# When the clearing of a DRAM scratch buffer is issued in a fused attention and mixture-of-experts kernel

## The chip, the cores and the metric

The kernel runs on one core of a Trainium2 chip. The metric is the device time of one execution in microseconds. Engines: TensorE (PE), VectorE (DVE), ScalarE (ACT), GpSimd (POOL) and SyncE (SP), which here only issues DMAs. DMAs are issued from SP's queue, and some from POOL's; both use the same 16 DMA engines.

## The reference

One transformer layer on x of 8 x 256 x 256, in float32:

```
x = x + attention(layernorm(x))   # 16 heads of 128, rotary positions, causal softmax
x = x + moe(layernorm(x))         # 2048 tokens, 8 experts of 176, the top 2 of a softmax gate,
                                  # and a shared expert of 352
```

## The kernel before

Work is ordered by hand. Each engine has its own program, and semaphores join them. Attention goes over 8 sequences (`b`), each over 16 heads (`h`); a float32 product is made of three matmuls on a high and a low part (`three`, L623). In every head ACT writes the high part of roped q and k (L1378), POOL adds the two halves of the rotation (`rope_sum`, L467) and subtracts the high part for the low one (`low`, L1581), and TensorE waits for that low part ahead of the scores two heads on (`scores`, L656).

Beside attention, three other jobs run in the same heads.

Weights of the experts: 30 "kept" pieces, five in each of sequences 1 to 6, at heads 0, 2, 4, 8 and 10. SP loads a piece into `stage` (`piece_in`, L501), ACT and POOL split it, and SP stores both parts in DRAM (`keep`, L533), once POOL's low part is there.

Routing, in sequences 1 to 7 for the tokens of the sequence before: their normalised rows are transposed and stored (`store_turned`, L1650, head 5), the gate is computed, and at heads 12 to 15 POOL scatters the rows to their experts' places in the DRAM buffer `rows_by_expert` with four indirect DMAs (`send`, L1700): two for the first choice, two for the second. Between them `second_place` (L1692, head 14) writes the second choice's target rows into the same tile, so it waits until the first two have landed:

```
def second_place(n):
    pool.wait_ge(scattered, 64 * n - 32)
```

At head 1 of the next sequence POOL waits for all four. The last sequence's scatters have buffers of their own.

Clearing: `rows_by_expert` must be filled with zero rows and spare result addresses ahead of the scatters into it. `clear(k, half)` (L493) does that for 256 rows of each of four experts, 1028 KB from DRAM to DRAM in rows of 1028 bytes; `k` goes to 8, where only 128 rows are left (514 KB). There are 18 of these. Each waits on SP until the one before has landed. Two stand ahead of the loop over kept pieces, the other 16 in it, and one more DMA (L548) fills the tail of the buffer when all have landed. POOL's `address` at head 12 of sequence b waits until 2b of them have landed.

SP is one queue in order: what stands behind a waiting clear waits as well. The kept pieces of sequence b are k = 5(b-1) to 5(b-1)+4, so `k % 5` is the piece's number within its sequence.

Of the kernel before, what the change touches and what calls it, by code (L numbers as in the profile page):

```python
# [54 lines left out]
def build(nc, x, wq, wk, wv, wo, gate_w, w1, w3, w2, sw1, sw3, sw2, cos_t, sin_t, mask_t, ident_t,  # L55
          order_t, base_t, own_t, route_t, plan_t, zero_t, out):
    ctx = ExitStack()
    with ctx:
# [379 lines left out]
        for n, (loads, _) in enumerate(pieces):  # L438
            total[slot_of(n)] += 16 * len(loads)
            staged_count.append(total[slot_of(n)])  # L440
# [31 lines left out]
        def _(sp):  # L472
# [13 lines left out]
            def clear(k, half):  # L486


                wait(sp, cleared, 16 * len(cleared_parts))
                rows, some = slice(k * S, min((k + 1) * S, REGION)), slice(half * E // 2, (half + 1) * E // 2)  # L490
                here = xs_d[0:E * REGION, :].rearrange("(e r) d -> e r d", e=E)[some, rows, :]
                zero = zero_t[0:E * S, :].rearrange("(e r) d -> e r d", e=E)[some]
                sp.dma_start(here, zero[:, 0:rows.stop - rows.start, :]).then_inc(cleared, 16)  # L493
                cleared_parts.append((k, half))

            def piece_in(n):
                m = user_before(n)
                if m is not None:
                    sp.wait_ge(w_lo[lo_by(m)], lo_count(m + 1, lo_by(m)))
                for view, src in pieces[n][0]:  # L500
                    sp.dma_start(view(stage[:, slot_of(n), :]), src).then_inc(staged[slot_of(n)], 16)  # L501
# [27 lines left out]
            def keep(k):  # L529

                sp.wait_ge(w_lo[1], lo_count(NATT + k + 1, 1))
                for part, there in kept_at[k]:
                    sp.dma_start(there, part).then_inc(kept[k % 2], 16)  # L533

            parts_left = [(k, half) for k in range(B + 1) for half in range(2)]
# [4 lines left out]
            for k in range(NK):  # L540
                keep(k)
                if k + 1 < NK:
                    piece_in(NATT + k + 1)
                if 1 <= k % 5 <= 3 and parts_left:
                    clear(*parts_left.pop(0))
            assert not parts_left
            sp.wait_ge(cleared, 16 * len(cleared_parts))
# [412 lines left out]
        def _(dve):  # L960
            def split_lo(n):
                _, seen = pieces[n]
                dve.wait_ge(w_hi, n + 1)
                for view, hi, lo in seen:
                    op = nc.vector.tensor_tensor(lo, view(stage[:, slot_of(n), :]), hi, ALU.subtract)  # L965
                op.then_inc(w_lo[0], 1)
# [392 lines left out]
        def _(act):  # L1359
            def split_hi(n):  # L1360
                _, seen = pieces[n]
                if n == NATT:
                    wait_pieces(act, NATT)
                if n >= NATT + 2:
                    act.wait_ge(kept[n % 2], kept_count(n - NATT - 2))
                act.wait_ge(staged[slot_of(n)], staged_count[n])
                for view, hi, lo in seen:
                    op = nc.scalar.copy(hi, view(stage[:, slot_of(n), :]))  # L1368
                op.then_inc(w_hi, 1)
# [427 lines left out]
```

## Time and profile before

| | us |
|---|---|
| median of 3 runs (762.46 to 763.0) | 762.76 |
| the profiled execution | 762.46 |
| its span | 760.6 |
| TensorE busy | 721.2 |
| VectorE busy | 645.4 |
| ScalarE busy | 529.0 |
| GpSimd busy | 493.8 |

The span runs from the first to the last instruction of the profiled execution. Busy time is that of an engine's own work; issuing a DMA from SP is not counted. Sequence 1 begins at about 107 us, and a sequence takes about 72 us. A DMA's landing time counts from the start of the instruction that issues it.

### The profile page before, as it was taken

How to read it: one execution, taken by the hardware profiler on the slowest of the kernel's cores; microseconds unless marked ns; L12 is line 12 of the kernel's file. 1: busy time of each engine (PE TensorE's matmuls, PEld its weight loads, DVE VectorE, ACT ScalarE, POOL GpSimd, SP SyncE). 2: the span in 40 equal slices, each digit the busy share in tenths (PEclk: the TensorE clock that was granted, in tenths of full speed). 3: DMA queues.
4: the chain of work that ended last, by engine and by line, in shares of the span. 5: the costliest groups of instructions: out<-in, count | busy, mean ns of one | idle time of the engine just before them, and what ended most of it. 6: DMA issues, size and time to landing. Idle time of an engine off the chain costs nothing.

```text
span 760.6 us, 16176 instructions
## 1 busy us (share of the span) xinstructions
PE 721.2 (95%) x5403; PEld 685.3 (90%) x5403; DVE 645.4 (85%) x1831; ACT 529.0 (70%) x1661; POOL 493.8 (65%) x512
## 2 busy tenths in 40 slices
PE   4899999999999999999999999999999797999994
PEld 4788999999999999999999999999999797999983
DVE  5898889988998989898989988898889465787858
ACT  4788777777777777777777777777677732566641
POOL 4878567777778777877777777777757312344410
PEclk9999999999999999999999999999999999999997
DMA  6554203321322143123302331312444602244455
GB/s 203 142 162 146 101 27 112 115 103 35 123 106 93 37 136 130 64 67 129 138 24 100 115 100 44 101 34 92 174 174 160 243 16 92 83 126 133 153 177 205
DMA packets 49338, 85.85 MB, mean 113 GB/s; under 512 B 8424, under 2 KB 40008, under 8 KB 47656
## 3 DMA queue, kind: packets, MB, share of 16 engines
q1 hardware_dynamic: 45208, 73.39, 28.6%
q0 software_dynamic: 4048, 11.42, 4.2%
q8 instruction: 44, 0.72, 0.4%
q14 instruction: 38, 0.31, 0.1%
HBM read 60.07 MB, written 44.59 MB: 138 GB/s over the span
## 4 chain that ended last, share of the span: by engine, by line
PE 80%; DVE 8%; ACT 4%; POOL 2%; issue 2%; DMA 2%; SPq 1%; DVEq 0%; POOLq 0%; ACTq 0%
PE bank L623 61%; PE bank L663 5%; PE bank L656 3%; PE bank L672 3%; DVE work L998 2%; PE bank L844 1%; PE bank L863 1%; PE bank L875 1%; PE bank L873 1%; DVE work L991 1%; ACT work L1385 1%; PE bank L772 1%; POOL work L467 1%; DVE w_lo L965 1%; ACT w_hi L1368 1%
## 5 line engine op out<-in xcount | busy, mean ns | idle before, releaser
L1581 POOL TENSOR_TENSOR qkt_lo<-work,qkt_hi 128x512 fp32r<-128x512 f32 x128 | 166.0, 1297 | 84.3 <-ACT qkt_hi L1378 84.3
L467 POOL TENSOR_TENSOR work<-work 128x512 f32<-128x512 f32 x127 | 165.3, 1302 | 47.5 <-DVE work L998 44.3
L998 DVE TENSOR_TENSOR work<-bank,sinn 64x512 f32<-64x512 f32 x256 | 176.2, 688 | 3.4
L623 PE MATMUL bank<-xnt_hi,w_lo 128*128 128x256 f32 x512 | 146.3, 286 | 2.8 <-POOL w_lo L1645 2.1
L1378 ACT CAST qkt_hi<-work 128x512 fp32r<-128x512 f32 x128 | 79.6, 622 | 96.2 <-POOL work L467 94.5
L623 PE MATMUL bank<-xnt_hi,w_hi 128*128 128x256 f32 x512 | 145.8, 285 | 0.0
L623 PE MATMUL bank<-xnt_lo,w_hi 128*128 128x256 f32 x512 | 145.8, 285 | 0.0
L1385 ACT ACTIVATE work<-work,bias 128x128 f32<-128x128 f32 (+1 forms) x256 | 112.7, 441 | 0.0
L991 DVE TENSOR_TENSOR work<-bank,cosn 128x512 f32<-128x512 f32 x128 | 88.0, 688 | 19.4 <-PE bank L623 18.9
L623 PEld LDWEIGHTS bank<-xnt_hi,w_lo 128*128 128x128 f32 x512 | 98.8, 193 | 3.6 <-DVE xnt_lo L1029 3.6
L623 PEld LDWEIGHTS bank<-xnt_hi,w_hi 128*128 128x128 f32 x512 | 99.2, 194 | 0.0
L623 PEld LDWEIGHTS bank<-xnt_lo,w_hi 128*128 128x128 f32 x512 | 99.2, 194 | 0.0
L623 PE MATMUL bank<-w_hi,att_lo 128*128 128x256 f32 x256 | 82.7, 323 | 0.2 <-DVE att_lo L1024 0.2
L623 PE MATMUL bank<-w_hi,xnt_hi 128*128 128x512 f32 (+1 forms) x256 | 82.1, 362 | 0.0
L1007 DVE CUSTOM_DVE_ANT_0 work<-bank,mask 128x128 f32<-128x128 f32 (+1 forms) x256 | 78.7, 345 | 1.1 <-PE bank L623 1.1
L623 PE MATMUL bank<-w_hi,xnt_lo 128*128 128x512 f32 (+1 forms) x192 | 72.6, 378 | 4.2 <-DVE xnt_lo L1161 2.9
L1707 POOL DMA_INDIRECT results_by_token<-v_late,stage x39 | 37.5, 962 | 58.9 <-DVE v_late L1201 58.9
L1024 DVE TENSOR_TENSOR att_lo<-bank,att_hi 128x256 fp32r<-128x256 f32 x128 | 54.1, 422 | 22.2 <-ACT att_hi L1418 19.5
L623 PE MATMUL bank<-w_lo,att_hi 128*128 128x256 f32 x256 | 72.2, 282 | 0.0
L623 PE MATMUL bank<-w_hi,att_hi 128*128 128x256 f32 x256 | 72.0, 281 | 0.0
L1019 DVE TENSOR_TENSOR pt_lo<-bank,pt_hi 128x256 fp32r<-128x256 f32 x128 | 53.4, 417 | 13.6 <-ACT pt_hi L1403 12.6
L663 PE MATMUL bank<-ident,work 128*128 128x128 f32 x384 | 63.1, 272 | 0.7 <-ACT work L1391 0.6
(163 smaller groups left out, 2124.5 us busy)
## 6 DMA issues: line engine op xcount, KB each, us to landing
rows_by_expert<-in_zero_t SPq DMA_DIRECT2D x17, 1028.0 KB
weights_split<-stage SPq DMA_DIRECT2D x40, 176.0 KB, 1.9
w_lo<-weights_split SPq DMA_DIRECT2D x4, 1408.0 KB, 9.4
stage<-rows_by_expert SPq DMA_DIRECT2D x39, 128.5 KB, 2.1
w_lo<-results_by_token SPq DMA_DIRECT2D x16, 256.0 KB, 5.2
w_hi<-weights_split SPq DMA_DIRECT2D x2, 1536.0 KB, 6.4
stage<-in_L_ffn_w SPq DMA_DIRECT2D x32, 88.0 KB, 2.1
weights_split<-stage SPq DMA_DIRECT2D x20, 128.0 KB, 1.8
```

Source lines behind the costliest of these rows:

```text
L467: eng.tensor_tensor(roped[:, a], rope_cos[:, a], rope_sin[:, a], ALU.add).then_inc(rope_add, 1)
L623: mm = pe.matmul(out, lhs[a], rhs[b], start=start and n == 0, stop=stop and n == 2, skip_group_check=more)
L663: mm = pe.transpose(p_t[:, k, :], prob[h % 2][:, k * P:(k + 1) * P], ident[:, :])
L991: nc.vector.tensor_tensor(rope_cos[:, a], p_qk[a][:, :, :], c, ALU.mult)
L998: op = nc.vector.tensor_tensor(rope_sin[lo:lo + 64, a], p_qk[a][hi:hi + 64, :, :], sn, ALU.mult)
L1007: nc.vector.tensor_tensor_reduce(prob[a][:, cols], p_s[a][:, t, keys], mask[:, m], -SCALE, BIG, ALU.add, ALU.min, bias[:, a, t:t + 1]).the ...
L1019: nc.vector.tensor_tensor(pts[1][:, :, :], p_t[:, 0:2, :], pts[0][:, :, :], ALU.subtract).then_inc(pt_lo, 1)
L1024: nc.vector.tensor_tensor(att[a][1][:, :], p_o[:, a, :], att[a][0][:, :], ALU.subtract).then_inc(o_lo, 1)
L1378: nc.scalar.copy(qkt[a][0][:, :, :], roped[:, a]).then_inc(qkt_hi, 1)
L1385: nc.scalar.activation(prob[a][:, c], prob[a][:, c], ACT.Exp, bias=bias[:, a, t:t + 1], scale=-1.0, accum_out=rsum[:, a, t:t + 1]).then_in ...
L1581: nc.gpsimd.tensor_tensor(qkt[a][1][:, :, :], roped[:, a], qkt[a][0][:, :, :], ALU.subtract).then_inc(qkt_lo, 1)
L1707: nc.gpsimd.indirect_dma_start(out=res_d, out_offset=bass.IndirectOffsetOnAxis(ap=x_slot[j % ESLOTS][:, D:RW].bitcast(I32), axis=0), in_=y ...
```

## The change

The condition under which a clear is issued behind a kept piece is another: before, behind pieces 1, 2 and 3 of each five, now behind pieces 2, 3 and 4.

```diff
                 if k + 1 < NK:
                     piece_in(NATT + k + 1)
-                if 1 <= k % 5 <= 3 and parts_left:
+                if k % 5 >= 2 and parts_left:
                     clear(*parts_left.pop(0))
```

## Rows read from the trace of the kernel before

**Rows 1.** The page: busy us, share of the span and instructions by engine.
```profile
PE 721.2 (95%) x5403; PEld 685.3 (90%) x5403; DVE 645.4 (85%) x1831; ACT 529.0 (70%) x1661; POOL 493.8 (65%) x512
```
**Rows 2.** By stretch: PE, PEld, DVE, ACT, POOL busy, PEclk, DMA, GB/s. Then TensorE's waits.
```profile
112.00:184.00 72.00, 72.00 (x567) 69.35 (x566) 65.28 (x187) 54.72 (x177) 55.72 (x59) 1.00 0.27 96
...
PE bank L623 <- DVE xnt_lo L1029: 0.5, 1, 0.5
```
**Rows 3.** Timeline of SP, 60 to 560 us: start, duration, line (L493 a clear).
```profile
122.81 0.63 SPq L493 DMA_DIRECT2D rows_by_expert<-in_zero_t  x1
...
136.66 0.64 SPq L493 DMA_DIRECT2D rows_by_expert<-in_zero_t  x1
...
149.58 0.95 SPq L501 DMA_DIRECT2D stage<-in_L_ffn_sw  x2
150.97 0.65 SPq L493 DMA_DIRECT2D rows_by_expert<-in_zero_t  x1
...
224.30 0.64 SPq L493 DMA_DIRECT2D rows_by_expert<-in_zero_t  x1
...
440.23 0.64 SPq L493 DMA_DIRECT2D rows_by_expert<-in_zero_t  x1
...
522.52 0.57 SPq L548 DMA_DIRECT2D rows_by_expert<-in_zero_t  x1
```
**Rows 4.** Timelines of POOL and PE at head 14, sequences 1, 2 and 5.
```profile
166.37 0.99 POOL L1700 DMA_INDIRECT rows_by_expert<-xn,slot  x1 [0.15 <-issue]
166.75 0.39 PE L656 MATMUL bank<-work 128*128 128x128 f32 x2
...
168.98 0.19 POOL L1692 TENSOR_SCALAR xn<-own 128x2 int32<-128x2 f32 x1 [0.28 <-DMA rows_by_expert<-xn,slot]
169.43 1.30 POOL L1581 TENSOR_TENSOR qkt_lo<-work,qkt_hi 128x512 fp32r<-128x512 f32 x1 [0.26 <-ACT qkt_hi L1378]
170.88 0.98 POOL L1700 DMA_INDIRECT rows_by_expert<-xn,slot  x1
171.09 0.39 PE L656 MATMUL bank<-work 128*128 128x128 f32 x2
...
238.13 0.99 POOL L1700 DMA_INDIRECT rows_by_expert<-xn,slot  x1 [0.16 <-issue]
...
454.71 0.99 POOL L1700 DMA_INDIRECT rows_by_expert<-xn,slot  x1
457.80 0.19 POOL L1692 TENSOR_SCALAR xn<-own 128x2 int32<-128x2 f32 x1 [0.76 <-DMA rows_by_expert<-xn,slot]
```
**Rows 5.** DMAs issued at 161.8, 233.5, 522.6, 535.3, 536.2, 128.9, 561.6: last, landing us.
```profile
rows_by_expert<-xn,slot POOLq DMA_INDIRECT x1, 4.2
...
rows_by_expert<-xn,slot POOLq DMA_INDIRECT x1, 5.9
...
rows_by_expert<-xn,slot POOLq DMA_INDIRECT x1, 5.5
...
w_lo<-weights_split SPq DMA_DIRECT2D x1, 1408.0 KB, 10.7
...
rows_by_expert<-xn,slot POOLq DMA_INDIRECT x1, 8.1
...
rows_transposed<-xt POOLq DMA_DIRECT2D x1, 256.0 KB, 8.2
...
rows_transposed<-xt POOLq DMA_DIRECT2D x1, 256.0 KB, 2.4
```
**Rows 6.** Busy time by stretch, columns as in rows 2: a clear with little else.
```profile
198.00:202.00 4.00, 4.00 (x35) 3.87 (x33) 3.75 (x12) 3.76 (x12) 3.05 (x4) 1.00 0.24 99
200.00:201.00 1.00, 1.00 (x9) 0.87 (x7) 0.99 (x4) 1.00 (x5) 1.00 (x2) 1.00 0.08 33
```
**Rows 7.** DMA queues, 155 to 182 us: packets, MB, share; POOL's queue, four scatters.
```profile
q0 software_dynamic: 192, 0.53, 5.5%
```
**Rows 8.** Busy time by stretch after TensorE's idle time around 640 us, columns as above.
```profile
643.00:649.00 6.00, 5.49 (x21) 4.95 (x21) 1.94 (x5) 1.17 (x4) 0.00 (x0) 0.50 0.38 112
```

## The prediction

> **What bounds the kernel now.** I read the page first: TensorE is busy 721.2 us, 95% of the span [rows 1]. Then the busy time by stretch: in the whole of sequence 1 (112 to 184 us) TensorE is busy for all 72.00 us at full clock, while GpSimd has 55.72 us [rows 2]. The only wait of a matmul between 112 and 560 us is 0.5 us long [rows 2]. So in the sequences around the change every microsecond that TensorE waits is a microsecond of the kernel, and nothing taken from another engine or from a queue can shorten it. The question is what TensorE nearly waits for. The GpSimd row of head 14 answers that: in each sequence b of 1 to 7, `second_place` (L1692) waits until the first two scatters (`send`, L1700) have landed, and all GpSimd work queues behind it, the lows of q and k that TensorE needs for its scores too.
>
> **What the change moves.** The count of clears stays: two ahead of the loop, 16 in it, the last a half one as the first of the last pair is. Issued bytes and instructions are the same, so that part costs 0. In each sequence of five kept pieces the clears went behind pieces 1, 2, 3 and now go behind 2, 3, 4, that is one piece later. Before, in sequence 1, they were issued at 122.81, 136.66 and 150.97 us; the second was held up until the first had landed, 13.85 us [rows 3].
>
> Afterwards the first goes behind piece 2. The clear that waited until 136.66 now was ready behind that piece, so the new first one starts ahead of 136.66 and has landed by 136.66 + 13.85 = 150.51; the loads behind piece 3 are issued until 149.58 + 0.95 = 150.53 us [rows 3]. The second starts there, 0.4 us earlier than the clear that stands there now. The third is ready two heads later, but must wait on SyncE for the second. Queued behind it on SyncE stands the next sequence's first piece alone, which waits for GpSimd's split in that sequence, so the wait itself costs 0. What changes is which transfer is in flight at heads 12 to 15: now none after the second clear, afterwards a whole 1028 KB clear.
>
> When does that third clear start? Chained clears take 13.85 us, but the second one shares its time with piece 4's stores and the first scatter. The first scatter of sequence 1, sent at 161.8, takes 4.2 us [rows 5] and lands at 166.0; undisturbed, it is 2.6 at most from the second scatter's start to the instruction that waited for it (166.37 to 168.98 [rows 4]). I read this as the end of the clear of 150.97, plus up to 0.5 us. So a second clear lasts about 14.6 us, and the third starts at 150.53 + 14.6 = 165.2 us. The second scatter starts at 166.37 [rows 4], 1.2 us later. Sequences 3 and 4 repeat this order. In sequence 2 it is 224.30 + 14.6 = 238.9 against 238.13 [rows 3, 4]: the scatter goes first. In sequence 5 piece 4 has fewer parts to store; with 14.3 it is 440.23 + 14.3 = 454.5 against 454.71 [rows 3, 4], 0.2 us ahead, and that third clear is a half one. Sequence 6 has one clear, at head 4 instead of 2, and its tail clear (L548) stays at 522.52; the sixth and seventh cost 0.
>
> **What a clear in flight does to a scatter.** With little else in flight, DMA engines are busy 0.24 of 16 at 99 GB/s (198 to 202 us) [rows 6]. That is four engines, all the time: the clear goes to four of the sixteen, one for each of its four experts. Records come in steps of 33 KB (one in 200 to 201 us, [rows 6]), which are 32 rows of 1028 bytes; at 99/4 = 24.8 GB/s such a piece holds an engine for 1.33 us. A scatter makes 192 packets in four sends [rows 7], 48 each, or three on each of 16 engines. If an engine takes pieces of the two queues in turn, the scatter waits for two to three pieces, 2.7 to 4.0 us. The rows that come nearest: the scatter at 522.63, just behind the tail clear of 522.52, landed in 5.5, and the first scatter of sequence 2 (233.5), under its third clear, in 5.9 [rows 5]: 2.9 and 3.3 late. I take a landing after 5.8, 3.2 late. The low end is the 4.2 of a scatter that meets only a clear's tail, 1.6 late; the high end is the whole clear, below.
>
> The Trainium skill (DMA: Bandwidth & Descriptors, section on queues, rings and completion order) says that each DMA engine goes round its queues and changes only between whole packets. By this rule the sum is the one I make; by the rows of the transposed store alone, weighed below as the first rival, it would be some 25 us more.
>
> **The sum.** In sequence 1 the second scatter would land at 166.37 + 5.8 = 172.2 instead of 168.98 us, when L1692 starts now [rows 4]. Of the 3.2 us two pieces are free: the next low (L1581) waits until 169.43 for ScalarE anyway, 0.25 us, and ends at 170.73, 0.36 before TensorE's scores at 171.09 [rows 4]. That leaves 2.6 us of TensorE stall. The spare time then is gone for heads 14 and 15, where a head with a scatter takes GpSimd 4.51 us (166.37 to 170.88) and TensorE 4.34 (166.75 to 171.09) [rows 4]: twice 0.17, 0.3 us more. So 2.9 us in each of sequences 1, 3 and 4, 8.7 together. In sequence 5 the scatter lands at 454.71 + 5.8 = 460.5 instead of 457.8 [rows 4]; 2.7 less a spare 0.6, with the 0.3, is 2.4. Sequence 2, where only the tail of the scatter can meet the clear, 0.5. Together 11.6 us. Gains: the transposed store (L1650) of head 5 meets no clear any more and will land in 2.4 instead of 8.2 us [rows 5], but GpSimd waits for it only at head 15: 0. Loads of pieces land sooner; ScalarE's waits for them are on no chain of TensorE's, and TensorE is full anyway: 0.
>
> The profiled execution took 762.46 us (760.6 of span and 1.9 around it), 0.3 below the median of 762.76. 762.46 + 11.6 = 774.1 us; against the median, 774.3. I predict 774.
>
> **Rivals.**
> (a) *The scatter waits for the whole clear.* For: the transposed store, issued about 6 us into a clear, took 8.2 us and landed 0.4 us behind the clear's end in sequence 1, against 2.4 with none in sequence 7 [rows 5]; the five stores under a full clear repeat this. Against: the scatter sent at 536.2, behind two loads of 1408 KB, took 8.1, while the second load took 10.7 from 535.3: it landed at 544.3, ahead of the load's 546.0 [rows 5]. And at 6 us into a clear only four or five pieces per engine were left, so taking turns ends there too. Price: in sequence 1 landing at 165.2 + 13.9 = 179.1, less 169.6, is 9.5 us; three times 28.5; sequence 5 with half a clear 4.7. TensorE's clock adds to it: after the idle stretch around 640 us the granted clock was 0.50 in 643 to 649 us [rows 8], the lower of its levels, 1.2 GHz. Six microseconds at half speed lose up to 3 each. Together 33 to 43: 796 to 806 us. Chance 0.16.
> (b) *Nothing happens, or too little to measure* (the case on the other side, not slower). Mechanism: the third clear starts after the second scatter in all sequences, as it does by my sum in sequence 2. It decides at 1 us behind the scatter's start, since descriptors take GpSimd 0.99 us. For sequence 1 the second clear would have to last 16.8 us instead of 14.6, or the scatter to be late by under 0.6 us, the spare time. Then 762.5 to 763.5. Against: the 2.9 and 3.3 us above. Chance 0.09.
> (c) *Faster*: the clear gone from heads 2 to 4 frees the loads. It could give back at most the 0.5 us that matmuls wait there. Chance 0.02 of over 0.2%.
> (d) *In between*: an engine has several pieces of the clear already under way when the scatter comes, and the delay is 5 to 7 us (5.6 late behind the big loads). 4.5 to 6.5 a sequence, 15 to 22 together: 778 to 785. Chance 0.15.
>
> **How the numbers follow.** My forecast (766 to 778) has 0.58, (d) 0.15, (a) 0.16, (b) and (c) together 0.11. The time is that of the likeliest, 774. For eight in ten I take the forecast, (d), and the low edge of (a): 764 to 796. No change here means within 0.2%, 1.5 us, what a measurement of this kernel can tell. Slower by more: 0.89; within: 0.09; faster: 0.02.
>
> **What would show it.** L1692 would stand 2.5 to 4 us later behind its second scatter in sequences 1, 3 and 4, with landings of 5 to 6.5 us and GpSimd idle before it; TensorE would show a wait for L1581 there, and its granted clock stays at 1.00. The transposed store would land in about 2.4. SyncE would show the third clear at about 165.2 us in sequence 1. Landings of 12 us and a clock of 0.50 behind the stalls would be (a); a third clear later than the second scatter would be (b), and a TensorE that goes on in spite of a late L1692 would mean that the spare time is larger than I read it.

## The result

The changed kernel takes 799.12 us (median of 4 runs, 794.67 to 802.41) against 762.88 for the kernel before: a ratio of 1.0467, with a 95% interval of 1.0413 to 1.0521. The forecast was 774, with a range up to 796. The direction and the place of the loss were right, the size was not. The profiled execution took 800.9 us, 799.1 of them span, 38.5 more than before.

### The profile page after: what moved, and what is told of

Its sections match the earlier page's. It is cut to its first block, busy times and chain, and to the rows that moved or that the text cites. A ratio compares the mean times of both kernels' runs of the same rounds, so it can differ in the third digit from the quotient of the medians.

```text
span 799.1 us, 16176 instructions
## 1 busy us (share of the span) xinstructions
PE 733.4 (92%) x5403; PEld 695.8 (87%) x5403; DVE 645.8 (81%) x1831; ACT 531.2 (66%) x1661; POOL 493.3 (62%) x512
## 4 chain that ended last, share of the span: by engine, by line
PE 53%; DVE 16%; POOL 12%; DMA 9%; issue 5%; ACT 5%; SPq 1%; POOLq 0%; DVEq 0%
PE bank L623 40%; DMA rows_by_expert<-xn,slot 6%; DVE work L998 5%; POOL work L467 5%; POOL qkt_lo L1581 4%; PE bank L663 3%; PE bank L656 2%; DVE work L991 2%; PE bank L672 2%; DVE work L1007 1%; DMA results_by_token<-v_late,stage 1%; DVE pt_lo L1019 1%; PE bank L844 1%; DVE w_lo L965 1%; ACT work L1385 1%
## 5 line engine op out<-in xcount | busy, mean ns | idle before, releaser
L1581 POOL TENSOR_TENSOR qkt_lo<-work,qkt_hi 128x512 fp32r<-128x512 f32 x128 | 165.9, 1296 | 83.1 <-ACT qkt_hi L1378 83.1
L467 POOL TENSOR_TENSOR work<-work 128x512 f32<-128x512 f32 x127 | 165.0, 1299 | 55.0 <-DVE work L998 49.1
L623 PE MATMUL bank<-xnt_hi,w_lo 128*128 128x256 f32 x512 | 149.0, 291 | 2.1 <-DVE xnt_lo L1029 2.1
L623 PE MATMUL bank<-xnt_lo,w_hi 128*128 128x256 f32 x512 | 148.4, 290 | 0.0
L623 PE MATMUL bank<-xnt_hi,w_hi 128*128 128x256 f32 x512 | 148.4, 290 | 0.0
L623 PEld LDWEIGHTS bank<-xnt_hi,w_lo 128*128 128x128 f32 x512 | 101.6, 198 | 3.0 <-DVE xnt_lo L1029 2.9
L623 PEld LDWEIGHTS bank<-xnt_hi,w_hi 128*128 128x128 f32 x512 | 102.0, 199 | 0.0
L623 PEld LDWEIGHTS bank<-xnt_lo,w_hi 128*128 128x128 f32 x512 | 101.9, 199 | 0.0
L656 PE MATMUL bank<-work 128*128 128x128 f32 x256 | 51.8, 285 | 31.2 <-POOL qkt_lo L1581 31.0
L1024 DVE TENSOR_TENSOR att_lo<-bank,att_hi 128x256 fp32r<-128x256 f32 x128 | 54.0, 422 | 18.5 <-ACT att_hi L1418 15.6
L656 PEld LDWEIGHTS bank<-work 128*128 128x128 f32 x256 | 39.3, 194 | 34.1 <-POOL qkt_lo L1581 34.0
```

Source lines behind the costliest of these rows:

```text
L467: eng.tensor_tensor(roped[:, a], rope_cos[:, a], rope_sin[:, a], ALU.add).then_inc(rope_add, 1)
L623: mm = pe.matmul(out, lhs[a], rhs[b], start=start and n == 0, stop=stop and n == 2, skip_group_check=more)
L656: pe.matmul(p_s[a][:, 0, 0:P], roped[:, a, 0, 0:P], roped[:, a, 1, 0:P], start=True, stop=True)
L1024: nc.vector.tensor_tensor(att[a][1][:, :], p_o[:, a, :], att[a][0][:, :], ALU.subtract).then_inc(o_lo, 1)
L1581: nc.gpsimd.tensor_tensor(qkt[a][1][:, :, :], roped[:, a], qkt[a][0][:, :, :], ALU.subtract).then_inc(qkt_lo, 1)
```

## The profile after

The waits of TensorE between 100 and 600 us, in total, times and longest. In the same stretch before it waited for no GpSimd low at all: there were the 0.5 us [rows 2] and 1.5 us behind 590 us, when these sequences were over.

```profile
PE bank L656 <- POOL qkt_lo L1581: 27.0, 5, 5.9
PE bank L623 <- DVE xnt_lo L1029: 0.5, 1, 0.5
```

Five waits of TensorE's scores for GpSimd's low part, one in each of sequences 1 to 5, 27.0 us together. Why GpSimd is late stands in the timelines of sequence 1, SP's first (L493 is a clear), then those of POOL and PE at head 14:

```profile
132.34 0.64 SPq L493 DMA_DIRECT2D rows_by_expert<-in_zero_t  x1
...
150.15 0.65 SPq L493 DMA_DIRECT2D rows_by_expert<-in_zero_t  x1
...
163.26 0.66 SPq L493 DMA_DIRECT2D rows_by_expert<-in_zero_t  x1
191.90 0.79 SPq L533 DMA_DIRECT2D weights_split<-stage  x2
```

```profile
165.93 0.99 POOL L1700 DMA_INDIRECT rows_by_expert<-xn,slot  x1 [0.15 <-issue]
...
175.14 0.19 POOL L1692 TENSOR_SCALAR xn<-own 128x2 int32<-128x2 f32 x1 [6.89 <-DMA rows_by_expert<-xn,slot]
175.30 1.26 POOL L1581 TENSOR_TENSOR qkt_lo<-work,qkt_hi 128x512 fp32r<-128x512 f32 x1
...
176.62 0.79 PE L656 MATMUL bank<-work 128*128 128x128 f32 x2 [5.80 <-POOL qkt_lo L1581]
```

The second scatter starts at 165.93, 2.7 us behind the third clear, and L1692 stands 6.89 us idle for it; before, 0.28 [rows 4]. Its low follows at once, and TensorE has waited 5.80 us by then. The DMA issued at 165.9, and the transposed store issued between 127 and 130 us (last, us to landing):

```profile
rows_by_expert<-xn,slot POOLq DMA_INDIRECT x1, 9.1
...
rows_transposed<-xt POOLq DMA_DIRECT2D x1, 256.0 KB, 2.9
```

The second scatter lands after 9.1 us (9.5, 9.3, 9.1 in sequences 2 to 4, and 7.9 in sequence 5, whose third clear is a half one). The store that took 8.2 [rows 5] now takes 2.9, and nothing became faster by it, as forecast. What follows the stall is seen by stretch (columns as in rows 2):

```profile
171.00:175.50 4.50, 0.00 (x0) 0.00 (x0) 0.69 (x3) 0.39 (x2) 0.36 (x2) 0.96 0.25 109
176.00:182.00 6.00, 5.38 (x22) 5.10 (x23) 1.99 (x6) 2.27 (x8) 5.08 (x6) 0.50 0.07 23
182.00:192.00 10.00, 10.00 (x81) 9.74 (x81) 8.20 (x23) 7.72 (x24) 6.03 (x6) 1.00 0.04 15
```

TensorE is idle, and for six microseconds after it the granted clock is 0.50, its level of 1.2 GHz: 22 matmuls in 6 us, against 81 in the next 10. The same level stands behind the other four waits, of 5.75, 5.95, 5.37 and 4.13 us, for about 4 to 6 us each; in some it is reached before the wait ends. So these stalls cost more than themselves. From sequence 1's first stored piece to sequence 2's it is 191.90 - 111.81 = 80.1 us now and 183.87 - 112.22 = 71.65 before: 8.4 us, 5.8 of waiting and 2.6 mostly of the slow clock. From sequence 1's to sequence 6's it is 398.5 against 360.6 us, so five sequences hold 37.9 of the 38.5 us, 27.0 of them waits for L1581 and 10.9 what follows them.

Why the scatter takes 9.1 us is seen in the DMA queues' records (q0 is POOL's queue with the scatter, q1 SP's with the clear; a record is what the profile counts as one packet; records, MB, share) in the four stretches 167.25 to 168, 168 to 170.5, 170.5 to 173.25 and 173.25 to 175 us:

```profile
q0 software_dynamic: 36, 0.10, 34.3%
...
q1 hardware_dynamic: 8, 0.26, 25.0%
...
q1 hardware_dynamic: 8, 0.26, 22.1%
q0 software_dynamic: 7, 0.03, 2.5%
...
q1 hardware_dynamic: 7, 0.23, 30.4%
q0 software_dynamic: 5, 0.00, 0.7%
```

The scatter has 48 records, three for each of 16 engines. 36, those of the twelve engines that the clear does not use, are done by 168. Then none comes for 2.5 us, while the clear's four engines work off eight of its 33 KB records. The other 12, as many as three for each of these four, come between 170.5 and 175, beside 15 of the clear's. I read two parts in the delay: some 3 us until the first of the scatter's packets on a busy engine comes up, and then turns, about one record of the clear, 1.33 us, for each packet. The forecast had the turns alone.

## The experiments

Each run is compared with the kernel before, measured beside it on the same chip: 763.61 us for the first four runs, 764.16 for the others. The waits, landings and clocks are those of one profiled execution of each.

**The third clear moved away from the scatters.**

```diff
-                if k % 5 >= 2 and parts_left:
+                if k % 5 in (0, 2, 3) and parts_left:
```

> The changed kernel, but with clears behind pieces 0, 2 and 3 of each five instead of 2, 3 and 4: the first two clears as in the changed kernel, only the third moved away from heads 12 to 15. Theory T (the whole loss comes from the third clear being in flight when the second scatter is sent, whose packets then wait their turn behind the clear's on four DMA engines): no clear in flight at head 13, landing of the second scatter about 2.6 us, time that of the kernel before, 762 to 764 us. Rival (the loss also comes from the later first and second clears, by way of stores and loads of the pieces): between 768 and 799 us.

It took 782.79 us, a ratio of 1.0239 (1.0214 to 1.0265). The landing of the second scatter is 2.5 or 2.6 us in sequences 1 to 4, and the wait at L1692 is 0.3: that loss is gone, as theory T says. But the time isn't back, so T is not the whole answer for this placement. The waits of ScalarE, 112 to 560 us at most (total, times, longest), and the load of piece 2, issued at 122.0:

```profile
ACT stage L1368 <- DMA stage<-in_L_ffn_w: 14.5, 8, 4.0
```

```profile
stage<-in_L_ffn_sw SPq DMA_DIRECT2D x1, 176.0 KB, 5.7
```

TensorE's longest group of waits (100 to 560 us), and a stretch just behind the first of them (granted clock, DMA share and GB/s last):

```profile
PE bank L772 <- DVE bias L1007: 10.2, 5, 3.6
...
132.00:136.00 4.00, 4.00 (x26) 4.00 (x25) 2.13 (x10) 2.48 (x10) 2.59 (x3) 0.67 0.51 170
```

The clear behind piece 0 (113.27 us) is still in flight when piece 2's load is issued, in the same queue behind it. It lands after 5.7 us, ScalarE wants it two heads after piece 1 and stands still, and TensorE's wait for VectorE (L772) is the end of that chain: load, ScalarE's split, softmax work of ScalarE and VectorE, TensorE. Before, ScalarE's waits for these loads were 3.8 us in all, the longest 1.4. The clock falls here too: the five waits of 1.4 to 3.6 us, each followed by eight small matmuls of 128x8, have 3 to 7 us at about 0.50 behind them. So the 22.7 us by which this span is longer than the one before are 10.2 of waiting and most of the rest slow clock. The clear has a second neighbour that it must not meet, which the forecast hadn't seen because neither of the two kernels puts it there.

**The clear on sixteen engines, in the new places.**

```diff
-                sp.dma_start(here, zero[:, 0:rows.stop - rows.start, :]).then_inc(cleared, 16)
+                sp.dma_start(here.rearrange("e r d -> r e d"),
+                             zero[:, 0:rows.stop - rows.start, :].rearrange("e r d -> r e d")).then_inc(cleared, 16)
```

> The changed kernel, with each clear's rows in another order (row outside, expert inside), so that it spreads over all 16 DMA engines instead of four; same bytes, same places in SP's queue. Theory T: 64 rows an engine last about 3 us, so a clear takes 5 to 6 us instead of 13.1, the third one starts at 160.2 us in sequence 1 and is over when the second scatter is sent at 165.9; 762 to 766 us. Rival (a scatter is slowed by any traffic into the same DRAM buffer, however it is spread): landings of the second scatter above 4 us and a time above 770 us.

768.94 us, 1.006 (1.0038 to 1.0082): 30 of the 36 us are back. The clear takes all DMA engines for a short time (busy time by stretch, share and GB/s last):

```profile
135.00:138.00 3.00, 3.00 (x25) 2.87 (x24) 2.97 (x11) 1.93 (x6) 1.99 (x2) 1.00 1.08 265
```

A share of 1.08 at 265 GB/s stands against 0.24 at 99 [rows 6]. The third clear starts at 160.42 us, and now the first scatter (161.52) meets it and lands after 7.8, at 169.3. The second, sent at 166.13, has it ahead in POOL's queue and lands at 169.9; over the five sequences it takes 3.7 to 4.6 us, and L1692 waits 1.5 to 2.4 us instead of 0.3. So spreading the clear doesn't spare a scatter that meets it, it makes the meeting short. T forecast 762 to 766 and missed: TensorE still waits 2.3 us for L1581, in three sequences, and I haven't located the other 3 us. The rival, which wanted a time above 770 us, doesn't hold either.

**Short runs on the same four engines.**

```diff
-                sp.dma_start(here, zero[:, 0:rows.stop - rows.start, :]).then_inc(cleared, 16)
+                for r, done in ((0, evens), (1, cleared)):
+                    sp.dma_start(here.rearrange("e (r two) d -> e r two d", two=2)[:, :, r, :],
+                                 zero[:, 0:rows.stop - rows.start, :].rearrange("e (r two) d -> e r two d", two=2)[:, :, r, :]).then_inc(done, 16)
```

> The changed kernel, with each clear made as two DMAs, one for the even and one for the odd rows: same bytes, again four DMA engines, but runs of 1028 bytes that can't be joined to the 33 KB that one record of the clear holds now. Theory T (turns by packet): smaller packets hold an engine for less time, the second scatter lands in 3 to 6 us instead of 9.1 to 9.5, and the time falls below 785 us. Rival (the scatter waits for whatever share of the clear was issued ahead of it, or for the whole clear): landing 9 us or later, time 795 us or more, and more yet if short runs make the clear itself longer.

Whoever waits for `cleared` waits for `evens` as well; the listing shows only the issue. 770.62 us, 1.0077 (1.0051 to 1.0103). The second scatter lands after 5.5 us in sequence 1, 3.4 to 5.0 in the other four. Its records in the stretches 167.75 to 168.5, 168.5 to 170 and 170 to 171.5 us:

```profile
q0 software_dynamic: 36, 0.10, 36.5%
...
q1 hardware_dynamic: 108, 0.11, 23.3%
...
q0 software_dynamic: 12, 0.03, 6.1%
```

A record of the clear is now one row of 1028 bytes (108 in 0.11 MB). The first part of the delay is still there, some 2 us in which the four engines bring nothing of the scatter. The second part is gone: all 12 remaining records come within 1.5 us. That tells the two parts from each other. With turns alone, three records of about 50 ns would have delayed nothing; with a wait for the whole clear, the landing would have been later than before, since this clear lasts longer (15.6 us from one to the next in sequence 1).

The time itself proves less. As this clear lasts longer, the third one is issued only 0.1 us ahead of the second scatter in sequence 1 (166.07 and 166.19), and 0.4 to 2.1 us behind it in sequences 2, 3 and 5: the overlap has changed too, and part of the gain comes from that. The fairer comparison is with the third scatter of each sequence, which meets the clear in full flight: it lands after 5.7 to 6.6 us, against the 9.1 to 9.5 of the second scatter under the long records.

**GpSimd meets the wait one head later.**

```diff
-                        if h == 14:
-                            second_place(b)
                         if h == 15:
+                            second_place(b)
                             next_own(b)
...
-                        if h == 14:
+                        if h == 15:
                             pool.wait_ge(own_done, 3 * b - 1)
                             send(xn2[:, 0, :], 1, 0)
-                        if h == 15:
                             send(xn2[:, 1, :], 1, 1)
```

> The changed kernel, with the second choice's row numbers (L1692) and its two scatters all at head 15 instead of heads 14 and 15: GpSimd meets the wait one head, 4.5 us, later. Theory T: the second scatter still lands after 9.1 to 9.5 us, but of the wait of 5.6 to 7.2 us in each of five sequences only 1 to 3 are left, and TensorE's clock stays at its upper level: some 1 to 3 us a sequence, 768 to 778 us. Rival (the time is lost to the DMA traffic as such and not to this wait of GpSimd): still 795 us or more.

777.27 us, 1.018 (1.0158 to 1.0203), within what T gives. The scatter is nearly as slow as ever, 8.4 to 9.2 us in sequences 1 to 4, so the traffic is the same and the time is not: it is the wait that costs. GpSimd's row of the timeline in sequence 1 (`second_place` is L1690 in this kernel):

```profile
174.66 0.19 POOL L1690 TENSOR_SCALAR xn<-own 128x2 int32<-128x2 f32 x1 [2.42 <-DMA rows_by_expert<-xn,slot]
```

And the engines by stretch behind it:

```profile
175.00:181.00 6.00, 4.66 (x35) 4.08 (x33) 3.84 (x11) 1.65 (x6) 4.79 (x6) 1.00 0.17 62
```

2.42 us of idle time instead of 6.89, and the granted clock stays at 1.00 in all these sequences. TensorE's waits for L1581 are 0.9 to 1.5 us each, and 0.8 us each stands behind them at the transposes of L663.

**One sequence alone.**

```diff
-                if k % 5 >= 2 and parts_left:
+                if (k % 5 >= 2 if k < 5 else 1 <= k % 5 <= 3) and parts_left:
```

> The new condition for the five pieces of sequence 1 alone, the old one for all others. Theory T (the loss is made once in each sequence, by its own second scatter behind its own third clear): one fifth of the 36 us, so 770 to 772 us, with a landing of 9 us in sequence 1 and 2.5 us in the others. Rival (the schedules of several sequences have to be shifted for the loss to build up): under 766 us, or a loss in later sequences too.

772.07 us, 1.011 (1.0062 to 1.0159): 7.9 us, with an interval of 4.7 to 12. One wait of TensorE for the low part is left (100 to 560 us at most):

```profile
PE bank L656 <- POOL qkt_lo L1581: 5.6, 1, 5.6
```

The landing is 8.9 us in sequence 1 and 2.5 in 2, 3 and 4. Sequence 1 pays for itself alone; five times 7.9 is 40, or 24 to 61 by the interval, and the whole loss of 36 lies in it.

**A clear of twice the length behind piece 4.** The list of clears is written out, as ((k0, k1), half) for the rows k0 x 256 to k1 x 256: one part behind piece 2, two parts in one DMA behind piece 4 (in sequence 5 only one and a half, as the buffer ends there). `address` waits for as many clears as cover its rows.

```diff
+        CLEARS = [((0, 1), 0), ((0, 1), 1), ((1, 2), 0), ((1, 3), 1), ((2, 3), 0), ((3, 5), 0), ...]
...
-                if k % 5 >= 2 and parts_left:
+                if k % 5 in (2, 4) and parts_left:
```

> The changed kernel, with two clears a sequence instead of three: one behind piece 2 as before, and behind piece 4 one of twice the length (two parts in one DMA, still four engines, some 26 us in flight); the filler rows' spare addresses are shared more, nothing else differs. Theory T2 (the scatter's packets wait for what the four engines have already fetched, about 3 us, and then take turns with the clear's 33 KB records, 1.33 us for each of three packets): the second scatter lands 8 to 11 us after its start though the clear goes on for 10 us more. Rival (a) of the prediction (it waits for the whole clear): landings of 18 us and more, a time of 840 us and above.

803.13 us, 1.0511 (1.0462 to 1.056). The second scatter of sequence 1 among the DMA issues (us to landing last):

```profile
rows_by_expert<-xn,slot POOLq DMA_INDIRECT x1, 9.2
```

And the stretches behind it (granted clock, DMA share and GB/s last):

```profile
175.00:179.00 4.00, 2.50 (x11) 2.50 (x12) 0.64 (x4) 0.06 (x1) 3.79 (x5) 0.50 0.29 123
179.00:183.00 4.00, 4.00 (x31) 3.87 (x30) 2.49 (x4) 3.36 (x11) 2.90 (x4) 0.92 0.32 131
183.00:187.00 4.00, 4.00 (x34) 3.87 (x33) 3.45 (x11) 2.97 (x11) 2.31 (x3) 1.00 0.06 15
```

The scatter of 165.75 lands at 175.0, but the clear goes on until about 183. The landings are 9.2, 9.1, 9.0 and 9.2 us in sequences 1 to 4, about the same as with the clear of 13 us. So rival (a) of the prediction, which had the right price, is wrong as a mechanism: by it the landing would have been at 183 instead of 175, and 8 us more in four sequences make 835 us. The likeness of the 9 us may be in part chance, though: here the clear starts at 160.31, the first scatter (161.13) meets it too and lands after 7.0, at 168.1, and the second, sent at 165.75, has it ahead in POOL's queue until then. Why that first scatter takes 7.0 and not 9 stays open.

The 11.6 us in sequence 5 is more than theory T2 gives, and the records explain most of it: this clear, of 384 rows an expert, has records of 0.05 MB instead of 0.03, and each of the four engines brings one of them every 2 us. Three turns of 2 us instead of 1.33 make 2 us more.

**The third clear behind the scatters.**

```diff
                 if k % 5 >= 2 and parts_left:
+                    if k % 5 == 4:
+                        sp.wait_ge(scattered, 64 * (k // 5 + 1))
                     clear(*parts_left.pop(0))
```

> The changed kernel, but SyncE issues the third clear of a sequence only when its four scatters have landed (about 178 us in sequence 1). Theory T: the wait of L1692 falls back to 0.3 us and that part of the loss is gone. The clear then stands in flight over the first heads of the next sequence, so the second price that the run with clears behind pieces 0, 2 and 3 showed may come in: ScalarE's wait for the load of a piece. 763 to 785 us, landings of the second scatter 2.5 us. Rival (the loss has another source than this overlap): still 795 us or more.

778.49 us, 1.0184 (1.0134 to 1.0233). The third clear of sequence 1 is issued at 178.21 us, the second scatter lands after 2.6 to 3.2, and L1692 waits 0.3 to 0.9: no wait of TensorE for L1581 is left among those listed. (L1692 is L1694 here.) In its place stand these, of ScalarE and of TensorE, 100 to 560 us:

```profile
ACT stage L1370 <- DMA stage<-in_L_ffn_w: 19.7, 8, 4.4
...
PE bank L625 <- DVE pt_lo L1021: 9.8, 4, 3.0
```

It is the second price again, in the next sequence's first heads: in sequence 2 a load of a piece is in transfer for 6.3 us from 185.37, and the chain from it runs over ScalarE and VectorE to the matmul of 193.22, which has waited 1.6 us.

**The old places on sixteen engines.** The second edit above, made in the kernel before.

> The kernel before (clears behind pieces 1, 2 and 3), with each clear spread over all 16 DMA engines. Theory T: TensorE was busy all the time in these sequences, so shorter clears give nothing: 762 to 764 us. Rival (a clear on all 16 engines delays loads and stores that a clear on four leaves alone): 765 to 772 us, which would also be the source of the 5 us that the same edit kept over the kernel before in the changed places.

764.48 us, 0.9999 (0.9974 to 1.0025). Shorter clears give nothing in the old places, where no second scatter met one, and they cost nothing measurable either. So the 5 us which the same edit kept in the new places come from the places; the waits of 1.5 to 2.4 us at L1692 are the part of them that I can name. No version that beats the kernel before came out of this.

## Why the prediction was wrong

- *What bounds the kernel; no gain from freed queues.* Right. TensorE was full, the store of head 5 got 5 us faster for nothing, and shorter clears in the old places changed nothing.
- *Where the loss arises.* Right: the second scatter behind the third clear, GpSimd's wait at L1692, and TensorE behind it. That moving this wait by one head brings back 22 us shows it.
- *When the third clear starts.* Mis-sized. I gave the second clear 14.6 us, because I took the landing of the first scatter at 166.0 for the clear's end; it took 13.1 (150.15 to 163.26). The trace before could have told: the last 33 KB records of the clear of 150.97 come by 162.0, and the scatter's last twelve between 165.0 and 165.5, with only small records of SP's queue around them. By my sum sequence 2 escaped and sequence 5 was marginal, at 0.5 and 2.4 us. In fact the third clear led in all five: at 245.43 against 246.07, and at 485.33 against 486.27 us, and both paid: landings of 9.5 and 7.9 us, against 2.5 with no clear beside them.
- *What a clear in flight does to the scatter.* This is the step that failed. I took a landing of 5.8 us, 3.2 late, from two scatters that met the end of a clear or a short one, and explained it by two to three turns. Measured are 9.1 to 9.5 in sequences 1 to 4, up to 7.0 late. The turns fit the records in number and length, but ahead of them a packet waits some 2 to 3 us more, as I read it for what the engine already holds. The rows that I used could not show it: the clear ended ahead of the full delay. My case (d) named this mechanism and a delay of 5 to 7 us, at a chance of 0.15, but priced it for the sequences of the forecast and without the clock.
- *The spare time.* About right: the landing was 6.6 us late and TensorE waited 5.8, so 0.8 was free where I had 0.6.
- *The clock stays at 1.00.* Wrong, a second step that failed: the sum had no term for it. At 5.8 us it fell to 0.50 for 6 us, and what follows the waits is 10.9 of the 38.5 us. Whether it would have held for stalls of 2.6 us is open: it held behind a wait of 2.2 us in the run with short runs, and fell behind waits of 1.4 us in the run with clears behind pieces 0, 2 and 3. I had the price, up to 3 us each, but gave it to rival (a) alone.
- *Rival (a).* 796 to 806 us held the measured time by accident: three sequences with 9.5 us each in place of five with about 5.4 of waiting. The long clear refutes it. That the transposed stores landed at the clear's end because as much of it was left as their own turns needed is what the forecast already weighed against (a); no run tested it.

With the measured terms the sum closes. The forecast's 11.6 us are 26.3 short of the 37.9: waits of 17.1 us in sequences 1, 3 and 4 where it had 8.7, and of 9.9 in sequences 2 and 5 where it had 2.9, and 10.9 behind the waits where it had nothing.

## What to carry to other kernels

A large DRAM-to-DRAM copy that nobody waits for is still not free. Its cost lies in who shares its DMA engines while an in-order engine waits for a small transfer, so list the awaited transfers of the stretch (here the scatters of heads 12 and 13 and the load two heads on) and place or cut the copy against that list. A disturbed transfer in the trace gives a lower bound only, if the disturbance ended before the transfer did. And where TensorE is the bound, price its clock with a stall: waits of 4.1 to 6.0 us here cost another 2.2 us each behind them. No simple limit of length comes out of these runs, so look at the granted clock behind each wait.

## What the runs showed of the hardware

A small transfer of three packets an engine landed 6.6 us late behind a copy with 33 KB records on four engines, and 3.2 to 4.1 late (the third scatters) behind the same bytes in runs of 1028 bytes. The Trainium skill (DMA: Bandwidth & Descriptors, section on queues, rings and completion order) has each engine go round its queues and switch between whole packets. The records agree from the scatter's first packet on a busy engine: 12 of its records among 15 of the clear's. By this rule alone the delay would be at most 4.0 us, three of the clear's records of 1.33 us; the 2.5 us without any of the scatter's come on top, and with single rows, where turns are worth nearly nothing, some 2 us still stand. That the engine has fetched this much of the copy ahead is my reading; no run measured it by itself.

A copy whose outermost dimension is 4 kept four of the 16 DMA engines busy (a share of 0.24, 99 GB/s); with the rows outermost it had all (the view gives a share of 1.08 at 265 GB/s).
